# Moving row sums from VectorE to ScalarE, and GpSimd's spread of x behind VectorE's spread of the peaks

### What is the reference?

```python
xw = jnp.einsum('ntd,dh->nth', x, Wx) + b
def step(prev_h, xw_t):
    next_h = jnp.tanh(xw_t + prev_h @ Wh)
    return (next_h, next_h)
_, hs = jax.lax.scan(step, h0, jnp.swapaxes(xw, 0, 1))
...
x = act_qdq(hs)
up = act_qdq(x @ lpbq_dequant(w_up).T)
gate = act_qdq(x @ lpbq_dequant(w_gate).T)
sig = fixed_qdq_u16(jax.nn.sigmoid(gate))
gate = act_qdq(gate * sig)
o = act_qdq(gate * up)
return o @ lpbq_dequant(w_down).T
```

### What does the change do?

Five parts of it touch the schedule. (1) In every step but 0 and 4, ScalarE sums two rows of x's second half ahead of its copies of h's grid parts, and no longer behind them. (2) ScalarE sums more rows of h, VectorE fewer: two more in steps 1, 2, 3, 5, 6 and 7, three more in step 8, one in step 9. ScalarE waits for both negations of h ahead of them. (3) In step 8 GpSimd's spread of x for step 10 waits for VectorE's spread of the peaks. (4) The filling matrix products behind the sending of the peaks go from 14 to 3. (5) The gate tiles are divided otherwise between steps 9 and 10.

```diff
--- before.py
+++ after.py
@@ -133,7 +133,7 @@
             if step == 0:
 
                 return FIRST_GATES.get(slot, range(0))
-            first = (NCH, NCH + SLOTS_PER_STEP - 1, GATES)
+            first = (NCH, 2 * NCH + 1, GATES)
             return [first[step - 1] + n for n in in_slot(slot, first[step] - first[step - 1])]
 
         def token_chunk(c):
@@ -314,8 +314,9 @@
         X_BANKS = 2
         HALVES = ((0, 1), (2, 3))
 
-        SCALAR_H_ROWS = {1: 1, 2: 4, 3: 2, 4: 2, 5: 8, 6: 8, 7: 8, 8: 6}
+        SCALAR_H_ROWS = {1: 3, 2: 6, 3: 4, 4: 2, 5: 10, 6: 10, 7: 10, 8: 9, 9: 1}
         SCAN_X_EARLY = range(FIRST_TILE_STEP + 1, PEAK_STEP + 1)
+        EARLY_ROWS = 2
         POOL_NEGATES_H = range(FIRST_TILE_STEP + 1, PEAK_STEP + 1)
         VECTOR_ROWS = {0: OWN // 2, 9: 3, 10: 2}
         ROWS_IN_SLOT = {(0, 2): range(0, 3), (0, 3): range(3, 6)}
@@ -325,7 +326,7 @@
         KEEP_CLOCK.update({t: (8, 0, 0) for t in range(1, PLAIN_STEPS)})
         KEEP_CLOCK[FIRST_TILE_STEP] = (0, 15, 0)
         KEEP_CLOCK.update({t: (9, 12, 0) for t in range(FIRST_TILE_STEP + 1, PEAK_STEP)})
-        KEEP_CLOCK[PEAK_STEP] = (14, 0, 14)
+        KEEP_CLOCK[PEAK_STEP] = (14, 0, 3)
         KEEP_CLOCK[PEAK_STEP + 1] = (4, 15, 0)
         KEEP_CLOCK[PEAK_STEP + 2] = (24, 0, 0)
         PARTS = 2
@@ -388,6 +389,9 @@
 
                 if u > 1:
                     pool.wait_ge(low_sums[X], G * (u - 1))
+                if u == PEAK_STEP + 2:
+
+                    pool.wait_ge(peaks_spread, 1)
                 spread(nc.gpsimd, X, u, f(x_piece[:, :, u, :]), slice(0, OWN)).then_inc(x_diag_ready, 1)
 
             def negate(c, u, i, done):
@@ -668,7 +672,8 @@
             def fold_h_rows(u):
 
                 act.wait_ge(low_copied[H], G * (u + 1))
-                act.wait_ge(h_negated[1], u + 1)
+                for done in h_negated:
+                    act.wait_ge(done, u + 1)
                 for n in range(OWN - SCALAR_H_ROWS[u], OWN):
                     row = links[H][:, n, 0:CHAIN - 1]
                     nc.scalar.activation(row, row, ACT.Copy, accum_out=h_sums[:, n:n + 1]).then_inc(h_rows_summed, 1)
@@ -777,6 +782,8 @@
                     side_work(t, 0)
                 if t == FIRST_TILE_STEP:
                     bias_tokens()
+                elif t:
+                    fold_x(t, OWN // 2, OWN // 2 + EARLY_ROWS)
                 for g in range(G):
                     copy_grid(H, h_prod[:, g, :], g, t)
                 if t == 0:
@@ -800,7 +807,7 @@
                 slot = GRID_SLOT + 1
                 side_work(t, slot)
                 if t:
-                    fold_x(t, OWN // 2, OWN)
+                    fold_x(t, OWN // 2 + (EARLY_ROWS if t != FIRST_TILE_STEP else 0), OWN)
                 if t in SCALAR_H_ROWS:
                     fold_h_rows(t)
                 for part, half in X_ORDER:
```

### Where does the old version spend its time?

One profiled execution on the slowest core, in us unless ns is written; L12 is line 12 of the kernel. 1 busy time (PEld: TensorE's weight loads), 2 busy tenths in 40 slices (PEclk: granted clock), 3 DMA queues, 4 the chain that ended last, 5 costly groups with the idle time before them and its releaser, 6 DMA issues. The chain is left out here.

```text
span 430.3 us, 5125 instructions; the slowest of 8 cores (424.9 to 430.3 us)
## 1 busy us (share of the span) xinstructions
PE 354.7 (82%) x1671; PEld 262.0 (61%) x1671; DVE 398.7 (93%) x615; ACT 379.6 (88%) x821; POOL 97.5 (23%) x75
## 2 busy tenths in 40 slices
PE   7767685785774788899899899896989779999897
PEld 5657574674663565475576576574565565675466
DVE  8999899799899999999999999999999899899973
ACT  9787898798899999899899899894999998996981
POOL 1663131122113121124134133143031110000001
PEclk9965998896896599999999999996999998888888
DMA  8400000000000000000000000000000000000000
GB/s 214 161 2 1 0 2 0 2 1 1 2 0 0 2 2 1 0 2 1 0 2 0 1 2 1 2 0 0 1 2 1 0 2 1 0 2 0 0 2 24
DMA packets 1898, 4.62 MB, mean 11 GB/s; under 512 B 464, under 2 KB 1104, under 8 KB 1744
## 3 DMA queue, kind: packets, MB, share of 16 engines
q1 hardware_dynamic: 1872, 4.30, 3.5%
HBM read 4.04 MB, written 0.26 MB: 10 GB/s over the span
## 5 line engine op out<-in xcount | busy, mean ns | idle before, releaser
L666 ACT ACTIVATE x_links<-x_links 128x384 f32<-128x384 f32 x163 | 84.4, 527 | 0.0
L397 POOL TENSOR_SCALAR x_links<-x_links 128x1016 f32<-128x1016 f32 x22 | 37.2, 1689 | 156.8 <-DVE x_links L903 150.9
L913 DVE TENSOR_REDUCE h_sums<-h_links 128x8 f32<-128x3064 f32 (+4 forms) x19 | 57.0, 3012 | 0.0
L502 PE MATMUL side<-hs_all,wT 128*128 128x512 f32 x96 | 48.3, 612 | 9.7 <-ACT gate L706 6.7
L903 DVE TENSOR_TENSOR_SCAN x_links<-keep,x_grid_part 128x1024 f32<-128x1024 f32 x22 | 50.9, 2313 | 1.5 <-ACT x_grid_part L634 1.5
L474 PE MATMUL h_prod<-ones,bias_in 128*128 128x512 f32 x165 | 46.9, 436 | 5.4 <-ACT h_links L642 5.4
L903 DVE TENSOR_TENSOR_SCAN h_links<-keep,h_grid_part 128x1024 f32<-128x1024 f32 x22 | 49.1, 2276 | 0.3 <-ACT h_grid_part L634 0.3
L294 POOL TENSOR_TENSOR x_diag<-mask,x_piece 128x2048 fp32r<-128x2048 f32 x10 | 36.4, 3649 | 33.9 <-DVE h_links L903 33.9
L642 ACT COPY x_links<-x_prod 128x512 f32<-128x512 f32 x44 | 36.7, 854 | 7.5 <-PE x_prod L452 7.0
L648 ACT ACTIVATE x_links<-x_links 128x512 int8<-128x512 uint8 x22 | 42.8, 1944 | 0.5
L474 PEld LDWEIGHTS h_prod<-ones,bias_in 128*128 128x128 f32 x165 | 32.9, 202 | 16.8 <-ACT h_links L642 6.6
(11 more groups left out here) (214 smaller groups left out, 1019.6 us busy)
## 6 DMA issues: line engine op xcount, KB each, us to landing
hs_all<-in_xT_all SPq DMA_DIRECT2D x1, 2048.0 KB, 11.3
gate<-in_w_ffn SPq DMA_DIRECT2D x1, 576.0 KB, 12.3
gate<-in_x_rep SPq DMA_DIRECT2D x1, 352.0 KB, 2.8
gate<-in_wx_rep SPq DMA_DIRECT2D x1, 256.0 KB, 3.5
gate<-in_wh_rep SPq DMA_DIRECT2D x1, 256.0 KB, 4.0
xT_own<-in_xT_own SPq DMA_DIRECT2D x1, 256.0 KB, 12.4
out<-o_sum SPq DMA_DIRECT2D x2, 128.0 KB, 1.8
wx<-in_wx SPq DMA_DIRECT2D x1, 64.0 KB, 3.7
```

The costliest lines, as they stand in the source:

```text
L397: nc.gpsimd.tensor_scalar(minus_slots(c)[:, rows, 0:P - 1], prefix_slots(c)[:, rows, 0:P - 1], -1.0, 1.0, ALU.mult, ALU.mult).then_inc(don ...
L502: nc.tensor.matmul(side[n % SIDE_BANKS], wT[:, j, m, :], token_chunk(c), start=True, stop=True).then_inc(y_ready, 1)
L666: nc.scalar.activation(row, row, ACT.Copy, accum_out=xw[:, u, n:n + 1]).then_inc(x_scalar_rows, 1)
L913: return v.tensor_reduce(h_sums[:, rows], links[H][:, rows, 0:CHAIN - 1], AX.X, ALU.add)
```

### What were the times without the change?

| what | value |
|---|---|
| time before, median of 3 (lowest to highest) | 429.8 us (427.4 to 430.54) |
| the profiled execution: its time, and its span on the slowest core | 432.05 us, 430.3 us |
| VectorE busy | 398.7 us, 93% |
| ScalarE busy | 379.6 us, 88% |
| TensorE busy | 354.7 us, 82% |
| GpSimd busy | 97.5 us, 23% |
| row sums on ScalarE, x: L666 | 163 activations, 84.4 us |
| row sums of h on VectorE: L913 | 19 instructions, 57.0 us |
| idle time of VectorE before its diagonal of h (L294), waiting for TensorE | 9.7 us in 8 gaps |

### What was predicted before the run?

The prediction took ScalarE and VectorE to share the limit where the change acts. Its terms, +3.0, +2.7 and -3.3 us (-4.7 less 1.4 given back), summed to +2.4 us, about 432 us; it chose 431.0 us, range 424.0 to 435.5.

### Faster or slower?

The edit hardly moved the run time (+0.43%).

| | us |
|---|---|
| before, median of 20 runs | 427.97 |
| after, median of 20 runs | 430.76 |
| after / before | 1.0043, 95% interval 1.0028 to 1.0059 |
| the profiled execution of after: its time, its span on the slowest core | 430.62, 428.8 |

The kernel became slower by 0.43%, or 0.0043 x 428 = 1.8 us (1.2 to 2.5 us by the interval). In some executions the cores of one die run at a lower clock; the ratios in this document leave those out, so a ratio need not be the quotient of two medians, and here the medians lie 2.8 us apart.

The account below looks back on a forecast made before the run.

Parts of the forecast that it names:

- The forecast's own sum: Whole kernel: 3.0 + 2.7 - 3.3 = +2.4 us, or about 432 us.
- the discount taken off it: Whole kernel: about 432 us lowered to 431.0 us, an error being likelier in the claim that ScalarE is rigidly the limit.
- Steps 1 to 3: ScalarE has no idle time before h's grid copies; early x rows delay them 1.0 us, loop 1.0 us longer each: +3.0 us.
- Steps 5 to 7: Early rows fill ScalarE's first gap, its wait for GpSimd widens as much; about 0.9 us in each step: +2.7 us.
- Step 8: Peaks' spread no longer beside GpSimd's spread: -3.4 us; three h rows fewer on VectorE: -1.3 us; together -4.7 us.
- Steps 9 and 10: ScalarE's early rows give back some 1.4 us of the 4.7 us gained before, leaving -3.3 us at the end.
- just as early: Step 8: with fewer filling products the gate tiles, for which ScalarE idled 5.96 us, follow no later.
- The rival with 422 us: ScalarE's gaps absorb early rows, VectorE's saved rows count: 0.4 us or more in six steps; faster by over 1%: 0.26.

### Why was the prediction right on the time, and which of its steps failed?

**The main cause.** The kernel got slower by a ratio of 1.0043, 1.8 us (medians 430.76 and 427.97 us), because the change handed 16 more row sums of h to ScalarE, and that cost more than step 8 gained. With these rows back on VectorE and everything else of the change kept, the kernel took 425.85 us beside 429.98 us for the kernel before, ratio 0.9895; so the extra h rows cost 1.5% or 6.3 us. Step 8's parts alone (GpSimd's spread of x behind the spread of the peaks, 3 filling products in place of 14) took 426.38 us beside 428.87 us, a gain of 0.55%.

**The forecast.** It said 431.0 us, no change worth the name, and the time was 430.76 us. That the two lie so close is in part luck. The forecast stood on 429.8 us, the median of three runs, and so meant +1.2 us; the kernel before measured 427.97 us in 20 runs, and the change cost 1.8 us by the ratio, 2.8 us by the medians. The forecast's own sum, +2.4 us, was nearer to that than the discount taken off it. The sum held because its four terms, two of them with a wrong reason, came out near the measured sizes.

**Steps 1 to 3: predicted +3.0 us, found between 0.6 and 3.0 us.** The sign held: two more h rows in each of these steps make tanh of step 3 come later. Its start, the median of the cores, was 134.32 and 132.41 us in two profiles of the old code up to there, 134.95 to 135.38 us in five of the new, 1.9 us more by the means. As the first of the two is from an unusually long execution (432.05 us), the predicted size may be right. The prediction's other half, that two early rows of x delay the grid copies by 1.0 us in each step, was seen (88.90 in place of 87.91 us in step 2), but a cost of it was not: with the early rows kept and the h rows given back, tanh of step 3 starts at 132.90 us.

**Steps 5 to 7: predicted +2.7 us, found 0.87 us for each full step, 2.6 us up to step 8; the mechanism was wrong.** The prediction said that early rows fill the gap ahead of the grid copies while the gap ahead of the h rows widens by as much, so that the early rows cost what they take. The gap did widen, from 0.74 to 1.74 us, and it was harmless: with the h rows of these steps back on VectorE it stayed at 1.78 us and a step took 31.75 us, as before. With the early rows undone instead, and the h rows left on ScalarE, the step stayed at 32.63 us. What costs is the later end of ScalarE's h rows. The waits of before and then of after, over the whole kernel (who waited, for whom, total us, times, longest):

```profile
ACT h_links L674 <- POOL h_links L397: 3.0, 4, 0.8
...
DVE z L933 <- ACT h_links L674: 0.6, 1, 0.6
```

```profile
ACT h_links L679 <- POOL h_links L401: 7.2, 4, 1.9
...
DVE z L940 <- ACT h_links L679: 3.7, 4, 1.4
```

The first wait is the harmless one. The second is VectorE's, ahead of tanh, for ScalarE's h rows (0.77 us in step 6, where six rows of its own were 0.8 us shorter than eight). The side tiles, for which TensorE waits on ScalarE, come later too, and TensorE, which works in order, reaches the new state's products 12.38 instead of 11.56 us after tanh's start. The number came out right by luck: the prediction charged a step for the two early rows, and the two h rows are what cost about as much.

The Trainium skill (Perfetto Trace Analysis, Optimizing Scalar/DVE Operations) says that where VectorE is saturated, "offloading some work to Scalar (or even GPSIMD) may make sense". Here VectorE was 93% busy and ScalarE 88%, and the offloaded rows cost 6.3 us: the measurement decides, and it says that the share of busy time was no test.

**Step 8: predicted -4.7 us up to tanh, found -4.4 us** (from the grid copies to tanh's start 17.62 in place of 21.98 us). With no rows moved it is -3.3 us, so the three h rows fewer on VectorE are worth 1.0 us, not 1.3. The peaks' spread of 256 elements fell from 3.77 to 0.43 us once GpSimd's spread of x came behind it. Before, it started at 290.68 us, 0.16 us after GpSimd's, and ended 0.3 us after it (294.45 against 294.15 us), as if it had stood still until GpSimd's had ended. By the Trainium skill (SBUF — State Buffer, Who interferes with whom), a VectorE instruction with two inputs in SBUF contends with a GpSimd instruction that reads SBUF, and the one that issues second fully blocks. The trace agrees, with the 3.77 and 0.43 us. The fewer filling products have no part in it: they come behind the spread, and with nine of them it took 0.43 us too.

**Steps 9 and 10: predicted that some 1.4 us of it are given back, found 2.1 us** (tanh of step 8 to tanh of step 10: 57.9 us before, 60.0 after). The reason given, ScalarE's early rows, was wrong: with the early rows kept and the h rows back on VectorE, this interval was 57.9 us. The step that failed beside it is that the gate tiles would follow "just as early" with fewer filling products. With 3 instead of 14, TensorE idled 2.88 us and ran the first four gate products in 3.61 us at a granted clock of 0.53, that is near its level of 1.2 GHz, where they had taken 1.88 us. With nine fillers the products took 1.98 us at full clock, and from tanh's start in step 8 to the next grid copies it took 15.16 us in place of 17.15 (14.65 before); from tanh of step 8 to tanh of step 10 it was 58.0 us. The Trainium skill (TensorE: Matmul & The Clock Gate, What's actually happening) states that the clock gate follows how busy the engine has been, and these rows agree. But the clock alone costs nothing either: with step 8's parts and no rows moved, the same idle time came, the products took 3.45 us, and the interval was 58.0 us. There the products started 0.93 us ahead of tanh, in the kernel after 0.1 us behind it. So the 2.1 us need both, tanh 1.0 us earlier by the moved rows and a TensorE that is late with the gate tiles; what the three h rows gained in step 8 was lost again behind it. In the time of the slowest core nine fillers changed nothing that can be measured (430.64 us), so the clock is not the main cause.

**The rival with 422 us**, that idle gaps on ScalarE take up the early rows and VectorE's saved rows count, was half true. In steps 5 to 7 the gaps did take up the early rows. The h rows saved on VectorE are seen to shorten only step 8 up to tanh, by 1.0 us, and that was given back.

### What carries over to other kernels?

Idle time of an engine that works in order is slack only if what it waits for doesn't itself hang on that engine's earlier work. In this kernel such a gap, about 1 us ahead of ScalarE's grid copies, took up work placed inside it at no cost; but work that made ScalarE end later ahead of it was not absorbed, and the gap moved along. Before moving work to balance two busy shares, follow one period: which engine's end of the moved work comes last, and who waits behind it in program order. And when an instruction takes nine times what its size asks (3.77 for 0.43 us), look for what another engine does in the same stretch.

### What did the runs show of the hardware that was not expected?

- A TensorE idle time of 2.88 us in step 8 came with the lower clock in the products behind it (0.53, 3.61 us for four; 0.55, 3.45 us with no rows moved); with nine fillers and 1.50 us of idle time the clock stayed at 1.00 (1.98 us).
- From tanh's start in step 10 to the end of VectorE's last instruction, cores of one execution with the same code take between 67.2 and 70.7 us (kernel before). With nine fillers tanh of step 10 came 1.6 us earlier than in the kernel after; the median core kept 1.2 to 1.5 us of it, the slowest core next to nothing.
- In steps 5 to 7 single intervals repeat between kernels to 0.05 us (T5 to T6, from tanh to tanh: 31.75 and 31.76, or 32.62 and 32.63), while the time up to tanh of step 3 differs by 1.9 us between two profiles of the same code up to there.
